# Mixture stage of a six-stage layer kernel: gates and first products kept in PSUM, four gate banks, two sum banks, the norm's scaling on ScalarE and its beta on GpSimd

### What does this kernel compute?

```python
def _L1_attn_ref(x, gate_W, value_W, gamma, beta):
    SHIFTS = (-32, -16, -4, -1, 1, 4, 16, 32)
    n = len(SHIFTS) + 1
    v = jnp.einsum('bld,ed->ble', x, value_W)
    stacked = jnp.stack([v] + [jnp.roll(v, -s, axis=1) for s in SHIFTS], axis=2)
    gates = jax.nn.sigmoid(jnp.einsum('bld,ed->ble', x, gate_W)).reshape(B, L, n, D)
    out = jnp.sum(stacked * gates, axis=2)
    mu = jnp.mean(out, axis=-1, keepdims=True)
    var = jnp.mean(jnp.square(out - mu), axis=-1, keepdims=True)
    return (out - mu) * jax.lax.rsqrt(var + LN_EPS) * gamma + beta
...
x = x + 0.5 * _L1_ffn_ref(_layernorm(x), L1_ffn_W_in, L1_ffn_b_in, L1_ffn_W_out)   # tree0
x = x + _L1_attn_ref(_layernorm(x), L1_attn_gate_W, L1_attn_value_W, gamma, beta)  # mix
x = x + 0.5 * _L1_ffn_ref(_layernorm(x), L1_ffn_W_in, L1_ffn_b_in, L1_ffn_W_out)   # tree1
```

### What was edited?

- A gate's sigmoid is written back to its own PSUM bank, or, for the gates 2, 5 and 8, to three SBUF rows of their own (gate_p) for GpSimd. There are four gate banks in turn, through all four batches.
- The product of a pair's first gate is written to PSUM as well, that of its second to SBUF; the pair's sum reads both.
- The sums of a batch go to bank 6 or 7 by turns. The value has two padded buffers, and the next batch's value is made behind gate 3.
- The mixture's norm has statistics tiles of its own. Its scaling moves from VectorE to ScalarE, its product of mean and factor to GpSimd, and its beta is added to X by GpSimd ahead of the residual add. The scaling of the layer norm of four passes (19 to 22) moves from VectorE to ScalarE.
- The last two tree outputs of tree0 stand between the first gates of the mixture, and the last two sums of the mixture between the first logits of tree1. The statistics of the last layer norms move into the first batch of tree1.

```diff
-        vpad = v_aug[:].rearrange("p t h e -> p (t h e)")[:, 0:L + 2 * PADV]
+        vpads = [v_aug[:].rearrange("p t h e -> p (t h e)")[:, i * (L + 2 * PADV):(i + 1) * (L + 2 * PADV)] for i in range(2)]
+        gate_p = rows(0, 3)
+        SUMS = 6
+        def sum_bank(b):
+            return (psR, psG)[b % 2]
-        SCALED = [7, 8, 9, *range(15, 19), 23]
+        SCALED = [7, 8, 9, *range(15, 24)]
```

```diff
 # GpSimd, mixture
-                    def mixture_rstd(b):
-                        if b == 0:
-                            return
-                        pool.wait_ge(S["mix"]["l_eps"], b)
-                        nc.gpsimd.tensor_tensor(rstd[:], veps[:], mhalf[:], ALU.pow).then_inc(S["mix"]["l_rstd"], 1)
+                    def mixture_rstd(lb):
+                        m = S["mix"]
+                        pool.wait_ge(m["l_eps"], lb + 1)
+                        pool.wait_ge(y_ps, NB * PHASES.index("mix") + lb)
+                        nc.gpsimd.tensor_tensor(m_rstd[:], m_veps[:], mhalf[:], ALU.pow).then_inc(m["l_rstd"], 1)
+                        pool.wait_ge(m["l_rstd"], lb + 1)
+                        nc.gpsimd.tensor_tensor(m_shift[:], m_nmean[:], m_rstd[:], ALU.mult).then_inc(m["l_shift"], 1)
...
+                        if b:
+                            rstd_of(n0 + b - 2)
+                            shift_of(n0 + b - 2)
+                        gate_product(0)
+
+                        pool.wait_ge(ln_xn, NB * p + b + 1)
+                        nc.gpsimd.tensor_tensor(X[:, TT * b:TT * (b + 1), :], X[:, TT * b:TT * (b + 1), :],
+                                                gb[:, 1, :].unsqueeze(1).to_broadcast([P, TT, P]), ALU.add).then_inc(s["beta"], 1)
+                        if b:
+                            mixture_rstd(b - 1)
+                        gate_product(1)
+                        gate_product(2)
```

```diff
 # ScalarE, mixture
+            def mixture_scaled(lb):
+                act.wait_ge(S["mix"]["l_shift"], lb + 1)
+                act.wait_ge(x_new, NB * PHASES.index("mix") + lb)
+                for c in range(TT):
+                    i = nc.scalar.activation(ln2[:, c, :], yT[:, c * P:(c + 1) * P], ACT.Identity,
+                                             scale=m_rstd[:, c:c + 1], bias=m_shift[:, c:c + 1])
+                i.then_inc(y_ps, 1)
...
                         for g in range(9):
-                            act.wait_ge(s["gate_ps"], 9 * b + g + 1)
-                            if g >= 3:
...
-                            nc.scalar.activation(act_s[:, g % 3, :], bank[:, g % 3, :], ACT.Sigmoid).then_inc(s["gate"], 1)
-                            if g == 2 and not first:
+                            j = 9 * b + g
+                            act.wait_ge(s["gate_ps"], j + 1)
+                            g_ps, i = bank[:, j % 4, :], g // 3
+
+                            if g % 3 == 2:
+                                act.wait_ge(s["prod_p"], at_least(3 * (b - 1) + i + 1))
+                            nc.scalar.activation(gate_p[:, i, :] if g % 3 == 2 else g_ps, g_ps, ACT.Sigmoid).then_inc(s["gate"], 1)
+                            if first and g == 1:
+                                value_copy(0)
                                 tail_copy(p, b)
-                            if g == 3 and not first:
-                                x_high(n0 + b - 2, before_of(b + NB - 1))
+                            if not first and g == 3:
+                                tail_copy(p, b)
+                                normalised(n0 + b - 2, before_of(b - 1))
+                            if g == 5 and not last:
+                                value_copy(b + 1)
+                            if not first and g == 6:
+                                mixture_scaled(b - 1)
+                            if not first and g == 7:
+                                x_high(n0 + b - 2, before_of(b - 1))
```

```diff
 # VectorE, mixture
-                        for i, g in enumerate((0, 1, 3, 4, 6, 7)):
...
+                        def product(g):
+                            j, i = 9 * b + g, g // 3
+                            dve.wait_ge(s["gate"], j + 1)
+                            sh = PADV + SHIFTS[g]
+                            g_ps = bank[:, j % 4, :]
+
+                            V.tensor_tensor(prod_v2[:, i % 2, :] if g % 3 else g_ps, g_ps, vpads[b % 2][:, sh:sh + L], ALU.mult).then_inc(s["prod_v"], 1)
+
+                        def pair(i):
+                            dve.wait_ge(s["prod_v"], 6 * b + 2 * i + 2)
+                            dve.wait_ge(s["summed"], at_least(6 * b + 2 * i - 5))
+                            V.tensor_tensor(prod_v[:, i, :], bank[:, (9 * b + 3 * i) % 4, :], prod_v2[:, i % 2, :], ALU.add).then_inc(s["pair_v"], 1)
+
+                        chain = n0 + b - 2
+                        product(0)
+                        if not first:
+                            wait_apart(dve, x_new, chain - NB + 1)
+                            statistics(chain, before_of(b - 1))
+                        product(1)
+                        if not first:
+                            aggregate(chain)
+                        pair(0)
+                        product(3)
+                        if first:
+                            tail_add(p, b, False)
+                        else:
+                            mixture_stats(b - 1)
+                        product(4)
+                        if not first:
+                            mixture_aggregate(b - 1)
+                        pair(1)
+                        product(6)
+                        if not first:
+                            mixture_gamma(b - 1)
+                            tail_add(p, b, False)
+                        product(7)
+                        pair(2)
+                        if not first:
+                            x_low(chain, before_of(b - 1))
```

```diff
 # TensorE, mixture
+            def gate_bank_free(b, g):
+                m = S["mix"]
+                if b < 0:
+                    return
+                if g % 3 == 2:
+                    pe.wait_ge(m["gate"], 9 * b + g + 1)
+                elif g % 3 == 1:
+                    pe.wait_ge(m["prod_v"], 6 * b + 2 * (g // 3) + 2)
+                else:
+                    pe.wait_ge(m["pair_v"], 3 * b + g // 3 + 1)
...
                         for g in range(9):
-                            pe.wait_ge(s["gate"], 9 * b + max(g - 2, 0))
-                            three(bank[:, g % 3, :], mix_hi[:, g + 1, :], mix_lo[:, g + 1, :], b).then_inc(s["gate_ps"], 1)
-                            if g in (3, 4, 6, 8):
-                                add_product(b, (3, 4, 6, 8).index(g))
-                            elif g < 2 and not (b == 0):
-                                add_product(b - 1, g + 4)
-                            if g == 2:
+                            j = 9 * b + g
+                            if j < 4:
+                                pe.wait_ge(S["tree0"]["silu"], NCH * NB - 2 + j // 2 * 2)
+                            else:
+                                gate_bank_free(*divmod(j - 4, 9))
+                            three(bank[:, j % 4, :], mix_hi[:, g + 1, :], mix_lo[:, g + 1, :], b).then_inc(s["gate_ps"], 1)
+                            if b == 0 and g < 2:
+                                if g == 0:
+                                    value(0)
+                                tree_out(p - 1, TREES * NB - 2 + g)
+                            if g in (4, 5, 7, 8):
+                                add_product(b, (4, 5, 7, 8).index(g))
+                            elif g in (1, 2) and b:
+                                add_product(b - 1, g + 3)
+                            if g == 3 and not last:
+                                value(b + 1)
+                            if g == 3 and b == 0:
                                 tail_T(p, b, renorm)
-                            if g == 3 and not (b == 0):
+                            if g == 6 and b:
                                 xn_T(n0 + b - 2)
...
-                    add_product(NB - 1, 4)
-                    add_product(NB - 1, 5)
-                    pe.wait_ge(s["gate"], 9 * NB)
```

```diff
 # first batch of tree1: TensorE, ScalarE, VectorE
+                            if i < 4 and after_mix(p, b):
+                                gate_bank_free(NB - 1, 5 + i)
                             three(bank[:, i % 4, :], tin_hi[:, i, :], tin_lo[:, i, :], b).then_inc(s["logit_ps"], 1)
+                            if i < 2 and after_mix(p, b):
+                                add_product(NB - 1, SUMS - 2 + i)
...
-                            if late and t == 0:
+                            if late and t == 2:
+                                normalised(n0 - 2, NB - 2)
+                            if late and t == 4:
                                 x_high(n0 - 2, NB - 2)
...
-                        if late:
-                            normalised(n0 - 2, NB - 2)
                         if first:
```

(83 more changed lines are left out.)

142 lines of the change are left out of this document (49 added, 93 removed).

### What did one profiled run look like?

One profiled execution on the slowest core, in us unless ns is written; L12 is line 12 of the kernel. 1 busy time (PEld: TensorE's weight loads), 2 busy tenths in 40 slices (PEclk: granted clock), 3 DMA queues, 4 the chain that ended last, 5 costly groups with the idle time before them and its releaser, 6 DMA issues. The chain is left out here.

```text
span 675.5 us, 9766 instructions
## 1 busy us (share of the span) xinstructions
PE 590.9 (87%) x3062; PEld 427.9 (63%) x3062; DVE 497.7 (74%) x1055; ACT 423.4 (63%) x679; POOL 334.4 (50%) x277
## 2 busy tenths in 40 slices
PE   4699899799979898598897999999788878979997
PEld 3577787544545455377685776776576766657774
DVE  5799887579785774878987767867377886847673
ACT  3466555578857773575664788788443337857774
POOL 2355556211020000567567688788332335857886
PEclk9799999679988889999998999999998888979999
DMA  7420333654654404130530000000000000000000
GB/s 247 162 90 37 126 127 94 151 151 88 156 127 95 79 1 148 80 126 7 183 125 2 0 1 1 0 1 1 1 0 1 0 1 0 2 0 16 17 16 16
DMA packets 21587, 41.83 MB, mean 62 GB/s; under 512 B 2896, under 2 KB 7632, under 8 KB 20272
## 3 DMA queue, kind: packets, MB, share of 16 engines
q1 hardware_dynamic: 21536, 41.21, 21.3%
HBM read 33.73 MB, written 7.47 MB: 61 GB/s over the span
## 5 line engine op out<-in xcount | busy, mean ns | idle before, releaser
L483 POOL TENSOR_TENSOR QS<-work,KS 128x512 fp32r<-128x512 f32 x72 | 94.4, 1312 | 124.9 <-ACT KS L571 124.8
L571 ACT ACTIVATE KS<-work 128x512 fp32r<-128x512 f32 x160 | 96.4, 628 | 49.6 <-DVE work L1119 48.8
L561 POOL TENSOR_TENSOR QS<-work,KS 128x512 fp32r<-128x512 f32 x88 | 112.1, 1299 | 29.5 <-ACT KS L571 29.1
L781 ACT ACTIVATE work<-bank,tb_s 128x512 f32<-128x512 f32 x128 | 81.7, 686 | 47.2 <-PE bank L1310 44.1
L1257 DVE SCALAR_TENSOR_TENSOR work<-bank,limit_s,work 128x512 f32<-128x512 f32 x128 | 89.6, 742 | 2.2 <-PE bank L1633 1.9
L1214 DVE TENSOR_SCALAR dec<-bank,tb_s 128x512 bf16<-128x512 f32 x64 | 48.0, 749 | 56.6 <-PE bank L1310 56.0
L725 ACT ACTIVATE work<-bank 128x1024 f32<-128x1024 f32 x64 | 77.8, 1247 | 17.6 <-PE bank L1508 11.4
L1308 PE MATMUL bank<-xhi,up_hi 128*128 128x512 f32 x144 | 61.8, 429 | 6.8 <-DVE work L1115 4.6
L1308 PE MATMUL bank<-xhi,tin_s 128*128 128x512 f32 x128 | 64.4, 503 | 0.0
L443 POOL TENSOR_TENSOR rstd<-veps,mhalf 128x4 f32<-128x4 f32 x24 | 28.9, 1205 | 71.5 <-DVE veps L880 71.5
L1149 DVE SCALAR_TENSOR_TENSOR work<-work,caps_s 128x256 f32<-128x256 f32 x64 | 45.3, 709 | 23.1 <-ACT work L725 22.7
(11 more groups left out here) (154 smaller groups left out, 1362.0 us busy)
## 6 DMA issues: line engine op xcount, KB each, us to landing
tin_s<-g_rows SPq DMA_DIRECT2D x32, 512.0 KB, 5.8
QS<-q_rows SPq DMA_DIRECT2D x14, 192.0 KB
KS<-k_rows SPq DMA_DIRECT2D x14, 192.0 KB
q_rows<-mix_w SPq DMA_DIRECT2D x8, 256.0 KB, 2.9
k_rows<-mix_w SPq DMA_DIRECT2D x8, 256.0 KB, 2.3
QS<-q_rows SPq DMA_DIRECT2D x18, 96.0 KB
KS<-k_rows SPq DMA_DIRECT2D x18, 96.0 KB
X<-in_x SPq DMA_DIRECT2D x4, 256.0 KB, 5.7
```

The lines of the kernel that those rows point to most:

```text
L483: nc.gpsimd.tensor_tensor(node_lo[j % LAG], h_s[:, j % 4, :], node_hi[j % LAG].bitcast(F32), ALU.subtract).then_inc(s["h_lo"], 1)
L561: nc.gpsimd.tensor_tensor(node_lo[j % NODES], h_s[:, j % 4, :], node_hi[j % NODES].bitcast(F32), ALU.subtract).then_inc(s["h_lo"], 1)
L571: return nc.scalar.activation(dst, src, ACT.Copy, **kw)
L781: nc.scalar.activation(act_s[:, j % 4, :], bank[:, j % 4, :], ACT.Silu, bias=tb[:, i:i + 1]).then_inc(s["silu"], 1)
```

### How fast was the old version?

| what | us |
|---|---|
| time before, median of 3 runs (lowest, highest) | 678.47 (676.63, 679.22) |
| the profiled execution: its own time, and its span | 677.41, 675.5 |
| mixture: the value's first matmul of batch 0, 1, 2, 3 starts at | 479.60, 495.31, 512.88, 531.21 |
| tree1: first matmul starts at | 556.96 |
| VectorE, one product L1279, mean (24) | 0.760 |
| VectorE, one pair L1282, mean (12) | 0.937 |
| GpSimd, one product L541, mean (12) | 1.306 |
| VectorE, scaling of the layer norm L886, four instructions | 1.12 |
| VectorE, scaling of the mixture's norm L928, four instructions | 1.10 |
| VectorE, gamma L937, beta L943, residual add L899, mean | 0.693, 1.656, 0.692 |
| ScalarE, one sigmoid L844, mean (36) | 0.597 |
| busy share of the span: TensorE, VectorE, ScalarE, GpSimd | 87%, 74%, 63%, 50% |

### What did the forecast say?

TensorE was to become the limit, at 14.5 us a batch instead of 18. Batches 10.5, first batch 1.5, entry 1.5 and exit 5.5 sum to 19 us of 678.5: 659.5 us, 8 times in 10 between 652 and 668.

### Did it help?

Change in run time: -3.9%.

The changed kernel takes 651.86 us (median of 4 runs, 649.95 to 654.81), the kernel before 678.85 us in the same comparison: a ratio of 0.9605, 95% interval 0.955 to 0.966, or 27.0 us less. The execution that was profiled is the slowest of the four: 654.81 us, span 653.0 us, 22.5 us less than the span before.

The account below looks back on a forecast made before the run.

Parts of the forecast that it names:

- The bound: Mixture batches: TensorE becomes the limit, at 13 us plus about 1.5 us of stalls a batch.
- The batches: Mixture: a batch takes 14.5 us instead of 18, three times, which makes 10.5 us.
- The forecast of VectorE's load: Mixture: VectorE falls from 15 to about 10 us a batch, as operations of 1.10, 1.12 and 1.66 us leave it.
- The borders: Entry to and exit from the mixture: filled waits save about 1.5 us at the entry and 5.5 at the exit.
- entry and first batch: Start of the mixture: gates fill waits at the entry, about 1.5 us; the first batch gives 1.5 us more.
- the exit's term: Mixture to tree1: interleaving sums and logits removes most of 7.5 us of TensorE idling, for 5.5 us.
- The way to the slower side: Mixture: in-order queues couple, each batch takes 19 us, the first tree batch is delayed, 683 us; slower was given 0.03.

Follow-up runs that it names:

- the eighth: The changed kernel with all of the norm's arithmetic back on VectorE, also in the first batch of tree1: 671.49 us, ratio 0.9882 to the kernel before.

### Why the time fell by 27 us where 19 were forecast

**The main cause.** The mixture's batches were bound by TensorE's waits for VectorE's pairs (a pair is the sum of two products of gate and value) and by matmuls at half clock behind them. In the kernel before, TensorE waited 2.19 and 2.37 us for the first pair of batches 0 and 1, 2.85 and 2.73 us for the last pair of batches 1 and 2, and 4.10 us for the last pair of all. Two parts of the change shorten the path to these pairs, and each was tried by itself. With the norm's arithmetic put back on VectorE inside the batches, the three batches between the first sums of batch 0 and batch 3 take 47.09 us instead of 41.08, and the kernel 664.64 us. With the gates and first products put back in SBUF they take 47.33, and the kernel 664.24 us. The kernel before, given the PSUM operands and their four gate banks alone, falls from 54.90 to 48.64 us there and gains 6.8 us in all (ratio 0.9899, 0.986 to 0.9938). One value buffer and one sum bank in place of two cost 2.6 us there, within the uncertainty of the time. 6.3 for the PSUM operands, 6.0 for the norm and 2.6 for the buffers make 14.9; the batches gained 13.8. That is no exact account: the figures are from single traces, the first two hold slow stretches as well as waits, and the parts share the same path. What the fourth gate bank gives without the operands was not tried.

**The bound, right.** The prediction took TensorE for the limit after the change, at 13 us a batch plus 1.5 us of waits. The first of the three batches takes 12.3 us, with TensorE busy throughout; the next two take 14.7 and 14.0 us, with one wait of 1.4 us each. That wait has the predicted source: VectorE's gamma (the norm's factor) stands behind ScalarE's scaling, which stands behind GpSimd's rstd (the reciprocal of the deviation), and the pair that frees the gate bank stands behind them all.

**The batches, too small: 10.5 us forecast, 13.8 measured.** This is the term that was mis-sized. I set 14.5 us against 18, three times; it was a mean of 13.7 against 18.3. Of the 3.3 us between the two gains, 0.9 lie in the 18, and 0.6 in the body of a batch, set at 13 us and measured at a mean of 12.8 without waits. The largest part, 1.8, lies in the waits: set at 1.5 us in each of three batches, they came in two, 2.7 us in all, as batch 0 has no mixture norm before it.

The clock is no part of this miss, as the 13 us were added up from full-clock matmuls and set against measured periods; but it is a large part of the gain, which the prediction did not say. TensorE's waits in these batches sum to 9.2 us before (0.32, 2.37, 2.85, 0.49, 2.73, 0.48) and 2.7 after, which gives 6.5 us. Behind the waits of 2.19, 2.37, 2.85 and 2.73 us a stretch of two sums and a gate, once with a transpose in it, took 4.07, 4.52, 4.11 and 3.88 us from start to start; the same instructions at full clock in the same trace take 2.51 us, and 2.94 with the transpose. The four differences make 6.1 us. The granted clock was 0.90, 0.83 and 0.91 in the three batches and is 1.00 after. The two make 12.6 of the 13.8; a little under half of the gain is thus the clock.

**The lock between VectorE and GpSimd, missing.** The prediction moved the 1.66 us of beta (the addition of the norm's offset) off VectorE as if that were its length, and credited nothing to the PSUM operands. Beta took 1.66 us only because GpSimd was at a product, as in these lines of the kernel before; with the norm back on VectorE and GpSimd not yet at its product, the same addition took 0.69.

```profile
512.94 1.57 POOL L541 TENSOR_TENSOR work<-work,v_aug 128x512 f32<-128x512 f32 x1 [1.88 <-ACT work L844]
513.39 1.67 DVE L943 TENSOR_TENSOR ck_x<-ck_x,gb_s 128x512 f32<-128x512 f32 x1
```

The forecast of VectorE's load, about 10 us a batch, came near for want of this: the 1.10, 1.12 and 1.66 us that were to leave it take its 15.2 only to 11.3. It was 10.4 and 9.9 us, as six products and three pairs take 1.2 us less with their operands in PSUM (means of 0.69 us, before 0.76 and 0.94). GpSimd, forecast at about 10 us, took 7.8 and 6.5. With both inputs in SBUF a VectorE product that started 0.11 us after GpSimd's, and ended 0.56 us after it, took 1.71 us; with one in PSUM it started 0.07 us after and took 0.69. The Trainium skill, "SBUF — State Buffer", section "Who interferes with whom", says that a VectorE instruction with two SBUF inputs contends with a GpSimd instruction that reads SBUF, over a pair of ports that it calls an exclusive lock, and that one with at most one SBUF input, outside the perf modes that use two ports, does not contend. This case's traces agree: 1.71 against 0.69 us. The norm's part is in part this lock too: with the norm back on VectorE the residual add met a GpSimd product and took 1.64 us instead of 0.69, 0.95 of the 1.5 us by which TensorE's wait grew (1.37 to 2.90 us).

**Why a microsecond on the path cost several.** With the operands back in SBUF, each of these meetings adds about 1 us, yet entry, batches and exit together lost 8.7 us. TensorE's wait at the end of a batch went from 1.37 to 2.75 us, 1.02 by the product and 0.37 by GpSimd's rstd ahead of it, and behind the longer wait the matmuls took 0.63 instead of 0.39 us, so that the lost time was the wait and then the slow stretch. In the mixtures of the eight traces no wait up to 2.0 us was followed by half clock (1.2 GHz); of those between 2.16 and 2.93 us most were (2.19, 2.37, 2.73, 2.85 us in the kernel before), but not all: one of 2.16, one of 2.57 and one of 2.75 us kept the full clock (2.4 GHz). This is no threshold: in tree1 of the kernel with one value buffer and one sum bank, a wait of 1.95 us was followed by half clock (0.63 us a matmul). The Trainium skill, "TensorE: Matmul & The Clock Gate", section "HAM oscillation — how this bites in real kernels", describes a kernel whose engine falls back to the slow clock at each wait of its loop, waits of 3 to 5 us. The trace of the kernel before agrees in kind, with granted clocks of 0.83 to 0.91 in the three batches, but behind shorter waits, of 2.19 to 2.85 us.

**The borders.** The entry runs from the last layer-norm transposes of tree0 to the mixture's first sum, the exit from the first sum of batch 3 to the second matmul with the path matrix in tree1. Forecast: 3.0 us for entry and first batch, 5.5 for the exit, which are cut a little otherwise. Measured: 3.6 and 4.7. Put back in series they cost 3.2 at the entry and only 1.5 at the exit. What remains of the exit is not the interleaving, to which the prediction gave it, but the earlier last pair, for which TensorE then waits 2.16 us instead of 4.10, and the full clock behind it. That the exit's term came near is luck.

**The rest.** Entry, batches and exit together gained 22.1 us where 19 were forecast. The median of 651.86 us lies 0.1 us below the range of 652 to 668 that was given 8 chances in 10, so the way was right and the size too small. The 27.0 us between the medians is more than the 22.1, since the profiled execution after was the slowest of its four (654.81 against a median of 651.86) and the profiled one before lay below its median (677.41 against 678.85): 4.4 us. Stretches of unchanged code varied as much: the part ahead of the mixture took 469.7 to 473.6 us in eight traces. The 2.4 us gained in the rest of tree1 cannot be assigned for that reason; seven of the eight traces have 111.7 to 114.2 us there, and the eighth, 119.1, had a wait of its own.

**The way to the slower side** that the prediction named, a coupling of the in-order queues that makes a batch 19 us long, is real but small: it is the wait of 1.4 us, with which a batch takes 14.7 and 14.0 us.

### What carries over to other kernels?

Follow the path to the instruction for which the matrix engine waits, and price on it each VectorE operation by its own length and by what GpSimd does at that time: operations of 1.6 to 1.8 us where the same shape alone takes 0.69 showed a meeting here, and one operand in PSUM ended it. Price a wait of TensorE together with the slow matmuls behind it; here, shortening waits of 2.2 to 2.9 us to 1.4 us or nothing returned nearly as much again through the clock (6.5 and 6.1 us). Undoing one part of a change can cost more than that part's instructions, so look at the wait that it lengthens, and keep the order of the other engines the same while you undo it.

### What did the runs show of the hardware?

- A VectorE multiplication of 128x512 f32 takes 0.686 to 0.697 us with an operand in PSUM, in or out, and 0.69 with both in SBUF when GpSimd is idle: PSUM cost nothing visible here, and spared up to 1.0 us beside GpSimd.
- The meeting works in both directions: GpSimd's rstd of 128x4 elements took 1.01 to 1.02 us in the changed kernel, and 1.38 to 1.39 in the mixture with VectorE's operands back in SBUF.
- Whether the clock falls is not settled by the length of the wait alone: in the kernel before with the PSUM operands alone, of two waits of 2.57 us for the last pair one was followed by half clock (2.01 us for the eight matmuls of a sum) and one was not. The waits of 1.36 to 1.38 us never were. What decides in between was not tried.
